# Two expert layers around an attention: gathers further ahead, and four smaller moves

### What does this kernel compute?

```python
x = x + 0.5 * ffn(layernorm(x)); x = x + attention(layernorm(x)); x = x + 0.5 * ffn(layernorm(x))

def ffn(x):                       # 9 experts, each 128 -> 352 -> 128, top 2
    logits = x @ Wr
    probs = softmax(logits)
    w, idx = top_k(probs, 2); w = w / w.sum()
    cw = scatter(w at idx)
    hidden = silu(einsum('th,ehi->tei', x, Wg)) * einsum('th,ehi->tei', x, Wu)
    return einsum('tei,eih,te->th', hidden, Wd, cw)
```

### Which lines change?

Five edits. The first batch of gathers has nine instead of six; the turns then are nine instead of ten. The attention's output bias is added to x one tile per head during the attention, instead of all 16 tiles in one GpSimd instruction at its start. In the feed-forward layers the standard deviations, and with them the normalised rows, are computed before the choice of experts instead of inside it, the statistics are aggregated four tiles at a time, and ScalarE loads its square root table during the attention's last step. The one-hot rows of 32 columns are compared, and multiplied by TensorE, in four steps of eight columns instead of two of sixteen. In the combination, TensorE's products of x with the identity come before the wait for the scatters, and 24 products of zeros into one of the accumulating banks stand where ten wider ones stood.

```diff
@@ -55,7 +55,7 @@
 FLIGHT = 4
 
 
-AHEAD = 6
+AHEAD = 9
 
 WEIGHTS = 4
 NO_ROW = K2 * T
@@ -454,17 +454,26 @@
             nc.vector.tensor_tensor(Wrc[:, :], Wr[:, :], PS[:, MEAN_BANK, 0:E], ALU.subtract).then_inc(centred, 1)
 
         def ffn_norm_vector(dve, s, x_ready, order=range(NT)):
+
+            order, counted = list(order), []
+
+            def aggregate(g):
+                dve.wait_ge(vstep, counted[g])
+                for i in order[4 * g:4 * g + 4]:
+                    last = nc.vector.bn_aggr(mv[:, i, :], stats[:, i, :])
+                return last
+
             for n, i in enumerate(order):
                 x_ready(n)
                 last = nc.vector.bn_stats(stats[:, i, :], X[:, i, :])
-            chain(dve, last)
-            for i in range(NT):
-                last = nc.vector.bn_aggr(mv[:, i, :], stats[:, i, :])
-            last.then_inc(s.ln.var, 1)
+                if n % 4 == 3:
+                    last.then_inc(vstep, 1)
+                    vcount[0] += 1
+                    counted.append(vcount[0])
+                    if n // 4 >= 1:
+                        aggregate(n // 4 - 1)
+            aggregate(NT // 4 - 1).then_inc(s.ln.var, 1)
             dve.wait_ge(s.ln.var, 1)
-            dve.wait_ge(s.logits, 1)
-
-        def ffn_deviation_vector(dve, s):
             nc.vector.tensor_scalar(var[:, :], mv[:, :, 1], LN_EPS, None, ALU.add)
             dve.wait_ge(s.ln.sd, 1)
             chain(dve, nc.vector.reciprocal(rstd[:, :], newt[:, :]))
@@ -473,17 +482,16 @@
             chain(dve, nc.vector.tensor_scalar(newt[:, :], newt[:, :], -0.5, 1.5, ALU.mult, ALU.add))
             chain(dve, nc.vector.tensor_tensor(rstd[:, :], rstd[:, :], newt[:, :], ALU.mult))
             nc.vector.scalar_tensor_tensor(shift[:, :], mv[:, :, 0], -1.0, rstd[:, :], ALU.mult, ALU.mult).then_inc(s.ln.rstd, 1)
-            nc.vector.tensor_tensor(wts[:, 1, :], wts[:, 1, :], rstd[:, :], ALU.mult).then_inc(s.top2, 1)
+            dve.wait_ge(s.logits, 1)
 
         def ffn_norm_scalar(act, s, f):
             rows = xn_dram[f].rearrange("(p i) d -> p i d", i=NT)
             for g in range(4):
+                if g == 3:
+                    act.wait_ge(s.ln.var, 1)
+                    nc.scalar.activation(newt[:, :], mv[:, :, 1], ACT.Sqrt, bias=eps[:, :]).then_inc(s.ln.sd, 1)
                 act.wait_ge(s.ln.T, g + 1)
                 nc.scalar.copy(XNT[:, g * CH:(g + 1) * CH], PS[:, XT_BANK[g % 2], :]).then_inc(s.ln.xnT, 1)
-            act.wait_ge(s.ln.var, 1)
-            nc.scalar.activation(newt[:, :], mv[:, :, 1], ACT.Sqrt, bias=eps[:, :]).then_inc(s.ln.sd, 1)
-            if f == 0:
-                nc.scalar.copy(tile_h[:, :, :], bc(c("jstart").unsqueeze(2), [P, SLOT_TILES, K2 * NT])).then_inc(casts, 1)
             act.wait_ge(s.ln.rstd, 1)
             by_pool = 0
             for i in range(NT):
@@ -498,6 +506,8 @@
                     act.wait_ge(s.ln.xn, i + 1 - by_pool)
                     act.wait_ge(s.ln.xn4, by_pool)
                     act.dma_start(rows[:, half, :], XN[:, half, :]).then_inc(s.xn_out, 16)
+            if f == 0:
+                nc.scalar.copy(tile_h[:, :, :], bc(c("jstart").unsqueeze(2), [P, SLOT_TILES, K2 * NT])).then_inc(casts, 1)
 
         def ffn_logits_tensor(pe, s, wait_x, tiles):
 
@@ -572,6 +582,9 @@
         def bc(ap, shape):
             return ap.to_broadcast(shape)
 
+
+        ONEHOT = 8
+
         def route_vector(dve, s):
 
             logits = PS[:, RAW_BANK, 0:NT * E].rearrange("p (i e) -> p i e", e=E)
@@ -592,7 +605,7 @@
                     chain(dve, nc.vector.scalar_tensor_tensor(L[:, :, :], pick[:, 0], -3.0e38, logits, ALU.mult, ALU.add))
             nc.vector.tensor_tensor(both[:, :, :], pick[:, 0], pick[:, 1], ALU.add).then_inc(s.both, 1)
             chain(dve, nc.vector.tensor_tensor(wts[:, 1, :], top[:, 1, :], top[:, 0, :], ALU.subtract))
-            ffn_deviation_vector(dve, s)
+            nc.vector.tensor_tensor(wts[:, 1, :], wts[:, 1, :], rstd[:, :], ALU.mult).then_inc(s.top2, 1)
             dve.wait_ge(s.ranks, 1)
             chain(dve, nc.vector.tensor_reduce(tot[:, :], PS[:, 4, 0:NT * E].rearrange("p (i e) -> p e i", e=E), AX.X, ALU.add))
 
@@ -620,9 +633,9 @@
             chain(dve, nc.vector.tensor_tensor(OA[:, :, :], tile_h[:, :, :], bc(place_h[:, 0:1, :], [P, SLOT_TILES, n]), ALU.is_equal))
             places.append(vcount[0])
             nc.vector.tensor_tensor(OA[:, :, :], OA[:, :, :], bc(token_h.unsqueeze(1), [P, SLOT_TILES, n]), ALU.mult)
-            for g in range(K2):
-                q = slice(g * NT, (g + 1) * NT)
-                nc.vector.tensor_tensor(OB[:, :, q], slot_h[:, :, q], bc(place_h[:, 1:2, q], [P, P, NT]), ALU.is_equal).then_inc(s.onehot, 1)
+            for g in range(n // ONEHOT):
+                q = slice(g * ONEHOT, (g + 1) * ONEHOT)
+                nc.vector.tensor_tensor(OB[:, :, q], slot_h[:, :, q], bc(place_h[:, 1:2, q], [P, P, ONEHOT]), ALU.is_equal).then_inc(s.onehot, 1)
 
             nc.vector.memset(wcur[:, :, :, F:], 0.0)
             dve.wait_ge(s.slots, 1)
@@ -671,8 +684,8 @@
             n = K2 * NT
             for q in range(n):
                 k = q // NT
-                if q % NT == 0:
-                    pe.wait_ge(s.onehot, k + 1)
+                if q % ONEHOT == 0:
+                    pe.wait_ge(s.onehot, q // ONEHOT + 1)
                 last = nc.tensor.matmul(PS[:, 5, k * SLOT_TILES:(k + 1) * SLOT_TILES], OB[:, :, q], OA[:, :, q],
                                         start=(q % NT == 0), stop=(q % NT == NT - 1))
             last.then_inc(s.slots, 1)
@@ -899,14 +912,14 @@
         def combine_tensor(pe, s, f):
 
             pe.wait_ge(s.y, MAIN_TILES)
-
-            near = MAIN_TILES - 3
-            pe.wait_ge(s.y_out[near % FLIGHT], 16 * (near // FLIGHT + 1))
-            keep_warm(10)
-            pe.wait_ge(s.y_done, 1)
             for q in range(PIECES):
                 nc.tensor.matmul(PS[:, q, 0:PT * P], ident, X[:, piece(q), :].rearrange("p i d -> p (i d)"), start=True, stop=False)
             pe.wait_ge(s.diagonals, 1)
+
+            near = MAIN_TILES - 3
+            pe.wait_ge(s.y_out[near % FLIGHT], 16 * (near // FLIGHT + 1))
+            for _ in range(24):
+                nc.tensor.matmul(PS[:, PIECES - 1, 0:PT * P], zeros_b[:, 0:P], zeros_b[:, 0:PT * P], start=False, stop=False)
             for q in range(PIECES):
                 pe.wait_ge(s.y_in[q], 16 * (f + 1))
                 for i in range(PT * q, PT * (q + 1)):
@@ -1492,6 +1505,8 @@
             last.then_inc(proj, 1)
 
         def project_scalar(act):
+
+            nc.scalar.activation(warm[:, :], warm[:, :], ACT.Sqrt)
             for g in range(4):
                 act.wait_ge(a_T, g + 1)
 
@@ -1622,9 +1637,10 @@
             prepare_gpsimd(pool)
 
 
-            pool.wait_ge(aln.xn, NT - len(POOL_TILES))
-            pool.wait_ge(safe_done, 1)
-            nc.gpsimd.tensor_tensor(X[:, :, :], X[:, :, :], bc(bo_rows[:, :].unsqueeze(1), [P, NT, D]), ALU.add).then_inc(bias_o, 1)
+            for i in range(NT):
+                pool.wait_ge(score, i * HEAD_TAKES + HEAD_TAKES // 2)
+                last = nc.gpsimd.tensor_tensor(X[:, i, :], X[:, i, :], bo_rows[:, :], ALU.add)
+            last.then_inc(bias_o, 1)
             layernorm_gpsimd(pool, S[1].ln)
             experts_gpsimd(pool, S[1], 1)
```

### Where does the old version spend its time?

How to read it: one execution, slowest core, us unless ns; L and a number is a source line. 1 busy time by engine, 2 the same in 40 slices (tenths; PEclk the granted TensorE clock), 3 DMA queues, 4 the chain that set the end, 5 groups by cost and what they waited for, 6 DMA issues and landing times.

```text
span 768.9 us, 14934 instructions
## 1 busy us (share of the span) xinstructions
PE 716.4 (93%) x5044; PEld 349.9 (46%) x5055; DVE 449.7 (58%) x614; ACT 617.9 (80%) x877; POOL 181.4 (24%) x182
## 2 busy tenths in 40 slices
PE   8799995898999999999999999999999998899956
PEld 4499993442222222222222222222222235799954
DVE  4622221778685695596587578569569558422212
ACT  4688860136999999999999999999999974688830
POOL 5467774272000000000000000000000001477771
PEclk9999998998999999999999999999999999999988
DMA  9323313054111001001001001100100000111115
GB/s 295 108 85 104 111 50 130 9 163 135 47 42 42 17 27 43 23 21 42 29 13 42 34 8 42 38 9 36 42 0 0 1 1 25 60 50 50 47 49 177
DMA packets 24948, 43.19 MB, mean 56 GB/s; under 512 B 4474, under 2 KB 16222, under 8 KB 23944
## 3 DMA queue, kind: packets, MB, share of 16 engines
q1 hardware_dynamic: 19144, 31.24, 12.6%
q0 software_dynamic: 4608, 8.93, 3.6%
q10 hardware_dynamic: 1152, 2.46, 0.8%
HBM read 30.74 MB, written 12.32 MB: 56 GB/s over the span
## 4 chain that ended last, share of the span: by engine, by line
PE 71%; ACT 8%; issue 7%; DVE 5%; DMA 5%; POOL 3%; SPq 0%; ACTq 0%; POOLq 0%; DVEq 0%
PE PS L1332 27%; PE PS L1305 19%; PE PS L710 10%; ACT shared L1377 7%; PE PS L719 5%; PE PS L979 3%; POOL y_dram L844 2%; PE PS L548 2%; DMA shared<-xn_dram,idx 2%; DMA y_dram<-shared,idx 1%; DVE X L922 1%; PE PS L702 1%; DMA shared<-y_dram 1%; PE PS L676 1%; PE PS L507 1%
## 5 line engine op out<-in xcount | busy, mean ns | idle before, releaser
L1377 ACT ACTIVATE shared<-PS 128x1024 f32<-128x1024 f32 x480 | 443.5, 1109 | 8.0 <-PE PS L1305 7.1
L1332 PE MATMUL PS<-shared,vslot 128*32 128x512 f32 x1920 | 257.2, 608 | 0.1
L1305 PE MATMUL PS<-qslot,kslot 64*128 64x512 f32 x1024 | 204.9, 464 | 7.8 <-ACT shared L1377 6.4
L1305 PEld LDWEIGHTS PS<-qslot,kslot 64*128 64x128 f32 x1024 | 86.6, 185 | 249.8 <-ACT shared L1377 242.5
L530 POOL TENSOR_SCALAR XN<-X,mv,rstd 128x128 f32<-128x128 f32 x9 | 7.3, 812 | 491.1 <-DVE shift L475 475.5
L710 PE MATMUL PS<-xgT,wcur 128*128 128x128 f32 x864 | 109.5, 277 | 2.1 <-ACT xgT L761 2.1
L1425 DVE SCALAR_TENSOR_TENSOR XNT<-XNT,cosT 128x2048 f32<-128x2048 f32 x48 | 110.0, 2292 | 1.6
L818 DVE TENSOR_TENSOR hidT<-PS,sg 128x384 f32<-128x384 f32 x72 | 40.1, 557 | 117.3 <-PE PS L710 67.3
L710 PEld LDWEIGHTS PS<-xgT,wcur 128*128 128x128 f32 x864 | 101.9, 192 | 3.3 <-issue 3.3
L1434 DVE STREAM_TRANSPOSE sg<-PS 128x512 f32<-128x512 f32 x16 | 11.5, 717 | 119.0 <-PE PS L1332 119.0
L844 POOL DMA_INDIRECT y_dram<-shared,idx x72 | 72.0, 1001 | 27.2 <-issue 14.6
(11 more groups left out here) (176 smaller groups left out, 504.1 us busy)
## 6 DMA issues: line engine op xcount, KB each, us to landing
kslot<-k_dram SPq DMA_DIRECT2D x30, 256.0 KB
shared<-y_dram SPq DMA_DIRECT2D x16, 256.0 KB, 4.8
qslot<-q_dram SPq DMA_DIRECT2D x31, 128.0 KB
xn_dram<-XN ACTq DMA_DIRECT2D x4, 512.0 KB, 2.6
k_dram<-shared SPq DMA_DIRECT2D x4, 512.0 KB, 3.0
q_dram<-shared SPq DMA_DIRECT2D x8, 256.0 KB, 3.1
Wgu<-in_L_ffn_Wg SPq DMA_DIRECT2D x1, 1584.0 KB, 10.7
Wgu<-in_L_ffn_Wu SPq DMA_DIRECT2D x1, 1584.0 KB, 14.3
```

The source lines that it names most:

```text
L1305: last = nc.tensor.matmul(PS[:, TAKE * (t % BUFS) + j, :], kslot[rows, r, kt * P:(kt + 1) * P].bitcast(F32R), qslot[rows, r, c_ // RG * CH ...
L1332: last = nc.tensor.matmul(PS[32 * c_:32 * c_ + 32, V_BANK[r], :], weights, powers, start=(at == 0), stop=(at == NT - 1))
L1377: nc.scalar.activation(EXP[:, u:u + TAKE, :], PS[:, b:b + TAKE, :], ACT.Exp, scale=LN2).then_inc(exped, 1)
```

### How long did it take before?

| what | us |
|---|---|
| time, median of 3 (range) | 768.65 (767.65 to 769.81) |
| the profiled execution: time, span | 770.69, 768.9 |
| TensorE busy (share of the span) | 716.4 (93%) |
| ScalarE busy | 617.9 (80%) |
| VectorE busy | 449.7 (58%) |
| GpSimd busy | 181.4 (24%) |
| 36 x 2 scatters: GpSimd busy, each | 72.0, 1.001 |
| 36 x 2 gathers: GpSimd busy, each | 69.6, 0.967 |

### What was predicted before the run?

GpSimd's queue of gathers and scatters was taken to set the end of both expert stages. Queue 5.3, routing 1.8, x's products 0.2, less 0.5 for the clock: 6.8 us of 768.65, so 761.8 us, range 758.8 to 765.4.

### What happened to the run time?

New time over old: 0.9927, so faster.

The changed kernel takes 763.35 us (762.09 to 765.18, six runs) against 769.53 us (767.65 to 769.81, six runs) of the kernel before: ratio 0.9927, 95% interval 0.9909 to 0.9945, so 6.2 us or 0.7% faster. The two profiled executions lie further apart than the medians, 760.0 us of span against 768.9.

A forecast was written before the change was run, and what follows sets the result against it.

The forecast's parts named there:

- 5.3 us for the hole: Both expert stages: nine gathers fill GpSimd's idle time before the first scatter, freeing 2.85 + 2.42, so 5.3 us.
- 1.8 us for routing: Routing, both stages: deviations ahead of the choice 0.5 us and finer one-hot steps 0.4 us per stage, together 1.8 us.
- 0.3 us of net loss in the combination: Combination: 0.2 us gained by x's products taken ahead, 0.5 us charged for TensorE perhaps losing its clock.
- 0.5 us for the deviations: Routing: deviations fill VectorE's gap before reading the ranks; moved ahead of the choice they fit before the logits, 0.5 us per stage.
- 0.4 us for the finer one-hot steps: Routing: with four steps only the last eight products follow VectorE's last comparison, 0.4 us per stage after two extra instruction starts.
- x's early products 0.2 us: Combination: x's products taken ahead hardly pay, as the load of y covered their 3.6 us nearly whole; 0.2 us gain.
- charged 0.5 us for TensorE's clock: Combination: TensorE may idle before the load of y lands and lose its clock; 0.5 us loss.
- the feared case: Attention: sixteen GpSimd adds hold VectorE at score copies, 0.8 us per head, 13 us in all, 775 us; chance of slower 0.05.

### Why was the prediction right, and where it was not?

**The main cause is the hole in GpSimd's queue.** The forecast was 761.8 us, from 5.3 us for the hole (GpSimd's idle time before the first scatter of each layer), 1.8 us for routing and 0.3 us of net loss in the combination; measured were 763.35 us, and 6.2 us of gain instead of 6.8. The remaining 0.9 us between forecast and measured time lie in the starting point, 768.65 us over three executions and 769.53 over six. GpSimd issues 72 gathers and scatters per layer, one every 1.28 us or so, and is the last engine to finish a layer's tiles. With nine gathers in the first batch the 3.15 and 2.72 us in which it waited for the first output tile became 0.30 us each, and the stretch from first gather to last scatter fell by 2.96 and 2.55 us, 5.51 us against the 5.3 forecast. The kernel before with nine gathers and no other edit took 763.67 us (ratio 0.9915 to the kernel before, 95% interval 0.9891 to 0.9939); the changed kernel with six gathers again took 770.43 us (ratio 1.0002, 0.9987 to 1.0016). Twelve gathers shorten the stretch no further (91.34 and 91.24 us against 91.40 and 91.31): it is the hole that counts, not the lead over TensorE. The size of the hole isn't fixed: 2.28 to 3.30 us were found in three kernels with six gathers (the kernel before, the changed one with six gathers again, and the kernel before with the routing edits alone), the wider the lower TensorE's granted clock from the first gather to the first scatter (1.00 and 0.87 at the ends), so the term of 5.3 us holds for the execution that it was read from. With nine gathers the stretch took 91.30 to 91.53 us at clocks from 0.82 to 1.00.

**That the sum came close is in part luck.** By the traces the queue gave 5.51 us, routing 2.68, and the combination took back 1.46, together 6.73 us. The forecast was 6.8 us with routing 0.9 us too low and the combination's loss 1.2 us too low, two errors that nearly cancel.

**Routing gave more than its term.** The step that sized it counted 0.5 us for the deviations that VectorE no longer does between ranks and totals, and 0.4 us for the finer one-hot steps, per layer. The traces show 1.42 and 1.26 us between the choice and the first gather. The two terms were right: in the first layer the ranks are read 1.23 us after the start of the choice's last instruction instead of 1.80, and from the slots' places to the list of rows it takes 5.33 us instead of 5.75 in both layers (22.17 to 27.50 us and 645.86 to 651.19 us in the changed kernel). Left out was where GpSimd's normalising of rows would go. It followed the deviations away from the rank arithmetic, whose instructions beside it had taken up to 0.33 and 0.47 us and take 0.17 and 0.24 us without it; from the totals to the slots' places the first layer went from 3.79 to 3.14 us. It now runs beside the choice, where one instruction took 0.53 us instead of 0.31 (0.32 in the kernel with the routing edits alone, so this is not a fixed cost): 0.57 + 0.42 + 0.65 - 0.22 = 1.42 us. In the second layer no instruction of the choice grew, and from the totals to the places it went from 3.41 to 3.14 us: 0.57 + 0.42 + 0.27 = 1.26 us. GpSimd's part in this is read from what ran side by side; no run moved its rows alone. With the routing edits alone the kernel took 767.0 us, ratio 0.9970 (0.9957 to 0.9982).

The Trainium skill, page SBUF — State Buffer, section SBUF: two separate sides, says that GpSimd and VectorE (in an operation of a two-port mode or with two inputs in SBUF) share one pair of ports as an exclusive lock, which one of them holds for a whole instruction. The trace of the kernel before agrees at the bias add: a VectorE instruction that took 0.17 us elsewhere took 4.51 us while GpSimd's add of 4.62 us ran. In routing the traces show less than that: in the changed kernel's second layer a VectorE instruction with two inputs in SBUF took its usual 0.31 us in the midst of a GpSimd one of 0.79 us, and those that grew beside GpSimd did so by up to 0.23 us; there the measurement decides.

**The combination was mis-sized.** The forecast gave x's early products 0.2 us and charged 0.5 us for TensorE's clock. The clock did fall: from 749 to 757 us, while TensorE adds the second outputs, the rows show a granted clock of 0.57, for most of the time the lower of its two levels (1.2 GHz), against 1.00, the higher one (2.4 GHz), in the same work of the kernel before.

```profile
749.00:757.00 8.00, 7.07 (x32) 0.57 0.86 284
```
```profile
761.00:769.00 8.00, 4.16 (x24) 1.00 0.73 252
```

These are windows of the changed kernel and of the kernel before (length, TensorE busy and instructions, granted clock, DMA share, GB/s). Ahead of it TensorE had paused 2.00 us for the load, where the kernel before had it at x's products until the load came. In the second layer that cost nothing net, 13.91 us against 13.90 from the marker (the memset on GpSimd that waits for all scatters) to the end, with the first piece added 4.2 us after the marker instead of 5.3. In the first layer the statistics of the sum are done 15.14 us after the marker instead of 14.14, but with the old combination put back into the changed kernel it was 15.33, so that microsecond is not put down to this edit. The loss came from a step that the forecast had taken as unchanged, the landing of the last scatter: the marker came late, 0.69 us in the first layer and 0.77 in the second, 1.46 us in all, and up to 1.4 us a layer in the kernels with six and with twelve gathers and this combination. The 24 narrow products stand right behind the wait for the third last scatter, and in all six layers of these three kernels a packet of 0.02 MB of instructions was moved between the last scatter's issue and its landing; in the eight layers with the old combination, where ten wide products of zeros stand at that place, there was none. With the products moved ahead of the wait, and nothing else, the packet was not there, and the last scatter landed after 2.31 and 2.36 us as in the kernel before; the kernel took 762.04 us, a ratio of 0.9897 (0.9876 to 0.9918) against the changed kernel's 0.9927 (0.9909 to 0.9945), so the marker shows it and the time alone doesn't. The packet takes 0.93 to 1.36 us, and the scatter's last data start between 0.02 us before its end and 0.10 us behind it in all six: they waited for it. That the two stood on one DMA engine is inferred; the trace doesn't name the engine of a packet.

The Trainium skill, page Runtime: NRT & Kernel Launch, section Instruction fetch mechanics, says that an engine's sequencer fetches instructions in blocks of 16 KiB over a DMA queue of its own, and that the crossing of a block is mostly hidden. The trace agrees on the block's size: one packet has 16384 bytes, the 0.02 MB of the views. That the cost is mostly hidden doesn't hold here, where 0.7 to 1.4 us fell on another queue's transfer, and the measurement decides.

**The bias adds did nothing that can be seen, as forecast.** They take GpSimd 1.86 us per head, 29.6 us in all instead of 4.62. Most of that looks like waiting: each of the 16 starts during one of VectorE's long steps and ends 0.31 to 0.32 us behind that step's end, and the step behind it takes 2.43 us instead of 2.29.

```profile
216.24 2.29 DVE L1436 SCALAR_TENSOR_TENSOR XNT<-cosT 128x2048 f32<-128x2048 f32 x1
216.99 1.86 POOL L1642 TENSOR_TENSOR X<-X,bo_rows 128x128 f32<-128x128 f32 x1 [26.35 <-PE PS L1318]
218.56 2.43 DVE L1438 SCALAR_TENSOR_TENSOR XNT<-XNT,cosT 128x2048 f32<-128x2048 f32 x1
```

So an add costs VectorE 0.14 us, not the 0.8 us of the feared case. The attention takes 448.5 to 449.5 us with them and 448.2 to 449.7 without, a range wider than the effect; the adds were not run alone. The feared end near 775 us, with every add holding up a score copy, did not come: VectorE waits 116.2 us for TensorE at its transposes in the attention, after 119.0 before, so it had room.

### What carries over to other kernels?

An engine that only issues transfers can be the one that ends a stage: count its issues, look for the idle time between its first and its last, and fill it with issues that must be made anyway; beyond the filled hole more lead brought nothing here. An edit that moves one engine's work also moves whatever that work releases, here GpSimd's rows beside VectorE's, and that was worth 0.43 and 0.27 us of routing's 1.42 and 1.26. Many small instructions right behind a late wait can bring instruction traffic to the one transfer that everything is waiting for; putting them ahead of the wait took it away here.

### What did the runs show of the hardware that was not expected?

One packet of instructions (0.02 MB) while a scatter of one tile was under way delayed its landing: from the scatter's issue to the memset behind it 3.00 to 3.73 us, in six of six cases with such a packet, against 2.31 to 2.36 us in the ten cases without one. The scatter's last data started when that packet ended, within 0.10 us. GpSimd's add of one 128 x 128 tile took 1.86 us in the attention, of which all but 0.3 us was spent beside a VectorE step that had begun before it; the add of 16 such tiles in one instruction at the attention's start took 4.62 us, 0.29 us a tile, and held VectorE for 4.51 us. GpSimd's idle time before the first output tile was 2.28 us at a granted TensorE clock of 1.00 and 2.72 to 3.30 us at 0.87 to 0.94.
